# Fused attention and mixture-of-experts layer: first table in three steps, three low parts of weights on GpSimd, small blocks scattered later, alternate values in other PSUM banks

### What is the reference?

```python
# S = 4096 tokens, D = 256, H = 512, E = 8 experts, top 2
x = x + attn(layernorm(x))                 # causal, one head of width D
#   Q, K, V = x @ Wq.T, x @ Wk.T, x @ Wv.T
#   out = softmax(mask(Q @ K.T / sqrt(D))) @ V @ Wo.T
x = x + moe(layernorm(x))
#   logits = x @ Wg ; top-2 of softmax, renormalised
#   h = relu(x @ W1[e] + b1[e]) ; y = h @ W2[e] + b2[e]
#   out = sum over the two chosen experts of score * y
```

### What does the change do?

- The transpose of the fourth pair (j = 3) goes from step 6 to step 3.
- The low part of one w1 job (n = 7, the last) and of two w2 jobs (n = 4 and 5) is computed by GpSimd, not VectorE. The w2 ones also run one step earlier in their engine's order.
- GpSimd still prepares the rows of blocks 0 and 1 where it did (steps 12 and 17), but scatters them in steps 24 and 26.
- The values of pairs j = 5, 7, 9, ..., 15 go to banks 3 and 4 of PSUM, which hold attention outputs of the small blocks before that and of block 15 later; those of the others stay in banks 6 and 7. A value product waits for the one before it in its own banks only.
- The first table (about 15 small operations in a chain on VectorE) stood in one step (145); it is now in three pieces in steps 145, 146 and 147.

```diff
-T_STEP = [None, None, 0] + [p + 4 for p in range(2, NP2 - 1)]
+T_STEP = [None, None, 0, 3] + [p + 4 for p in range(3, NP2 - 1)]
...
+W1_POOL, W2_POOL = (E - 1,), (E - 2 - 2, E - 1 - 2)
...
-        ps_x, ps_v, ps_r = ps[:, 5, :], ps[:, 6:8, 0:WW], ps[:, 7, :]
+        v_apart = [V_STEP[j] is not None and OUT_STEP[BIG - 1] < V_STEP[j] and j % 2 == 1 for j in range(NP2)]
+        assert V_STEP[-1] < PV_STEP[first(BIG)]
+        ps_v = [ps[:, 3:5, 0:WW] if a else ps[:, 6:8, 0:WW] for a in v_apart]
+        ps_x, ps_r = ps[:, 5, :], ps[:, 7, :]
...
             def values(j):
                 p = SEQ[j]
                 pe.wait_ge(xt_done, j + 1)
-                if j > 0:
-                    pe.wait_ge(v_done, j)
-                take(r_bank, (v_done, j + 1))
+                before = [i for i in range(j) if v_apart[i] == v_apart[j]]
+                if before:
+                    pe.wait_ge(v_done, before[-1] + 1)
+                if v_apart[j]:
+                    pe.wait_ge(logit_ready, BIG)
+                else:
+                    take(r_bank, (v_done, j + 1))
...
+            def first_tiles():
                 tiles_of(0, 0.0)
+
+            def first_experts():
                 V.tensor_copy(full[:, 0], cnt[:, 2])
                 link(V.tensor_tensor_scan(full[:, 1], ones_e[:], cnt[:, 2], 0.0, ALU.mult, ALU.add))
...
+            def first_rows():
                 link(V.tensor_reduce(tab_c[:, 2:3], past[:, 1], AX.X, ALU.add))
...
                     if k == TAB:
-                        first_table()
+                        first_tiles()
+                if s == R_STEP[TAB] + 2:
+                    first_experts()
+                if s == R_STEP[TAB] + 3:
+                    first_rows()
...
                 for n in at_step(W1_STEP, s - W1_WAIT):
-                    w1_low(n)
+                    if n not in W1_POOL:
+                        w1_low(n)
                 for n in at_step(W2_STEP[:E - W2_LATE], s - W2_WAIT - 1):
-                    w2_low(n)
+                    if n not in W2_POOL:
+                        w2_low(n)
...
+            def w2_low(n):
+                e, place, _ = W2_JOBS[n]
+                pool.wait_ge(w2_hi_done, n + 1)
+                pool.wait_ge(w2_done, n)
+                apart(pool)
+                G.tensor_tensor(w2_lo[:, place, 0:HC * D], w2_lo[:, place, 0:HC * D].bitcast(F32),
+                                w2_hi[:, place, 0:HC * D].bitcast(F32), ALU.subtract).then_inc(w2_done, 1)
...
                 for b in at_step(R_STEP, s - 1):
                     prepare_rows(b)
-                    if b != NP2 - 4:
+                    if BIG <= b != NP2 - 4:
                         scatter(b)
+                for b in range(BIG):
+                    if s == V_STEP[-1] + 1 + 2 * b:
+                        scatter(b)
+                for n in W1_POOL:
+                    if s == W1_STEP[n] + W1_WAIT:
+                        w1_low(n)
+                for n in W2_POOL:
+                    if s == W2_STEP[n] + W2_WAIT:
+                        w2_low(n)
```

More of the change, by code:

```diff
@@ L565, in values @@
                 pe.wait_ge(xt_done, j + 1)
-                if j > 0:
-                    pe.wait_ge(v_done, j)
-                take(r_bank, (v_done, j + 1))
+                before = [i for i in range(j) if v_apart[i] == v_apart[j]]
[5 more added lines that the diff above has]
+                    take(r_bank, (v_done, j + 1))
                 for a in range(2):
                     tok = slice((2 * p + a) * P, (2 * p + a + 1) * P)
-                    ins = three(ps_v[:, a],
+                    ins = three(ps_v[j][:, a],
                                 [((xt_hi[:, c, tok], xt_lo[:, c, tok]), (wb_hi[:, c], wb_lo[:, c]))
@@ L636, in weigh_values @@
                     pe.wait_ge(logit_ready, k if k <= BIG else k - 1)
+                    if k in (BIG, BIG + 1):
+                        pe.wait_ge(v_done, NP2)
                     if k == BIG + 1:
-                        pe.wait_ge(v_done, NP2)
                         pe.wait_ge(slots_ready, BIG)
@@ L864, in v_high @@
                 for a in range(2):
-                    nc.scalar.activation(x_logit[:, 2 * p + a], ps_v[:, a, VL:WW], ACT.Copy, scale=x_std[:, j, a:a + 1])
-                copy(v_hi[:, 2 * p:2 * p + 2, 0:VL], ps_v[:, :, 0:VL]).then_inc(v_hi_done, 1)
+                    nc.scalar.activation(x_logit[:, 2 * p + a], ps_v[j][:, a, VL:WW], ACT.Copy, scale=x_std[:, j, a:a + 1])
+                copy(v_hi[:, 2 * p:2 * p + 2, 0:VL], ps_v[j][:, :, 0:VL]).then_inc(v_hi_done, 1)
             def q_high(k):
@@ L1057, in v_low @@
                 dve.wait_ge(v_hi_done, j + 1)
-                low(v_lo[:, 2 * p:2 * p + 2], ps_v[:, :, 0:VL], v_hi[:, 2 * p:2 * p + 2, 0:VL]).then_inc(v_done, 1)
+                low(v_lo[:, 2 * p:2 * p + 2], ps_v[j][:, :, 0:VL], v_hi[:, 2 * p:2 * p + 2, 0:VL]).then_inc(v_done, 1)
             def q_low(k):
@@ L1195, in tiles_of @@
                 link(V.tensor_copy(cnt[:, 2], cnt_i[:]))
-            def first_table():
+            def first_tiles():
                 tiles_of(0, 0.0)
+            def first_experts():
                 V.tensor_copy(full[:, 0], cnt[:, 2])
@@ L1561, in scatter, with w1_low @@
                         scatter_rows(b, k, c)
+            def w1_low(n):
+                e, place, _ = W1_JOBS[n]
+                pool.wait_ge(w1_hi_done, n + 1)
+                pool.wait_ge(w1_done, n)
+                apart(pool)
+                G.tensor_tensor(w1_lo[:, :, place], w1_lo[:, :, place].bitcast(F32), w1_hi[:, :, place].bitcast(F32),
+                                ALU.subtract).then_inc(w1_done, 1)
+            def w2_low(n):
+                e, place, _ = W2_JOBS[n]
+                pool.wait_ge(w2_hi_done, n + 1)
+                pool.wait_ge(w2_done, n)
+                apart(pool)
+                G.tensor_tensor(w2_lo[:, place, 0:HC * D], w2_lo[:, place, 0:HC * D].bitcast(F32),
+                                w2_hi[:, place, 0:HC * D].bitcast(F32), ALU.subtract).then_inc(w2_done, 1)
             def fetch_w1(e):
```

### What does the profiler show before the change?

One profiled execution on the slowest core, in us unless ns is written; L12 is line 12 of the kernel. 1 busy time (PEld: TensorE's weight loads), 2 busy tenths in 40 slices (PEclk: granted clock), 3 DMA queues, 4 the chain that ended last, 5 costly groups with the idle time before them and its releaser, 6 DMA issues.

```text
span 766.5 us, 18177 instructions
## 1 busy us (share of the span) xinstructions
PE 729.3 (95%) x5534; PEld 695.8 (91%) x5535; DVE 562.4 (73%) x1429; ACT 416.6 (54%) x837; POOL 291.1 (38%) x452
## 2 busy tenths in 40 slices
PE   7889899999999999999999999789999999999994
PEld 6788899999999999999999998669988988898994
DVE  3678567787777878778788888967777666666662
ACT  4467656676665766667566665634343343434331
POOL 6245600023040505141251444555656444344444
PEclk9999999999999999999999999999999999999997
DMA  9100202211010111120121422844456554454443
GB/s 302 57 15 29 70 29 83 83 56 44 29 42 24 55 49 36 50 70 29 48 86 36 183 80 83 251 150 76 81 97 129 103 83 72 69 83 74 77 66 40
DMA packets 48302, 59.79 MB, mean 78 GB/s; under 512 B 4960, under 2 KB 41568, under 8 KB 47968
## 3 DMA queue, kind: packets, MB, share of 16 engines
q1 hardware_dynamic: 32752, 37.26, 15.8%
q0 software_dynamic: 14656, 21.00, 14.8%
q10 hardware_dynamic: 816, 0.53, 0.2%
HBM read 32.53 MB, written 26.25 MB: 77 GB/s over the span
## 4 chain that ended last, share of the span: by engine, by line
PE 82%; DVE 8%; issue 3%; ACT 3%; POOL 2%; DMA 0%; DVEq 0%; POOLq 0%; SPq 0%; ACTq 0%
PE ps L542 51%; PE ps L649 8%; PE ps L653 7%; PE ps L651 7%; PE ps L774 4%; PE ps L612 2%; DVE pair_max L1082 1%; DVE ring_lo L1037 1%; DVE ring L1108 1%; POOL xg_rows L1553 1%; PE ps L559 1%; PE ps L626 0%; PE ps L685 0%; DMA start<-in_L_attn_Wk 0%; DVE x L1123 0%
## 5 line engine op out<-in xcount | busy, mean ns | idle before, releaser
L649 PE MATMUL ps<-v_hi,p_hi 128*128 128x266 f32 x528 | 155.3, 294 | 9.4 <-DVE ring_lo L1037 7.6
L1593 POOL DMA_INDIRECT out<-y_sb,xf x71 | 110.7, 1559 | 122.9 <-ACT y_sb L999 58.2
L542 PE MATMUL ps<-q_hi,xt_hi 128*128 128x256 f32 (+1 forms) x544 | 154.8, 284 | 0.0
L542 PE MATMUL ps<-q_lo,xt_hi 128*128 128x256 f32 (+1 forms) x544 | 154.6, 284 | 0.0
L542 PE MATMUL ps<-q_hi,xt_lo 128*128 128x256 f32 (+1 forms) x544 | 154.5, 284 | 0.0
L653 PE MATMUL ps<-v_hi,ring_lo 128*128 128x266 f32 x528 | 151.8, 288 | 0.0
L651 PE MATMUL ps<-v_lo,p_hi 128*128 128x264 f32 x528 | 151.2, 286 | 0.0
L1037 DVE TENSOR_TENSOR ring_lo<-ring,p_hi 128x512 fp32r<-128x512 f32 (+1 forms) x136 | 91.1, 670 | 42.7 <-ACT p_hi L892 42.5
L876 ACT COPY ring<-ps 128x512 f32<-128x512 f32 (+1 forms) x136 | 78.1, 574 | 72.3 <-PE ps L542 72.3
L649 PEld LDWEIGHTS ps<-v_hi,p_hi 128*128 128x128 f32 x528 | 100.5, 190 | 11.9 <-DVE ring_lo L1037 8.9
L542 PEld LDWEIGHTS ps<-q_lo,xt_hi 128*128 128x128 f32 x544 | 104.8, 193 | 0.0
(11 more groups left out here) (209 smaller groups left out, 1672.2 us busy)
## 6 DMA issues: line engine op xcount, KB each, us to landing
xf<-xg_rows SPq DMA_DIRECT2D x71, 130.0 KB, 2.4
w_lo<-in_L_ffn_W SPq DMA_DIRECT2D x16, 512.0 KB, 3.8
x<-in_L_attn_in_features SPq DMA_DIRECT2D x16, 256.0 KB, 2.8
out<-x SPq DMA_DIRECT2D x16, 256.0 KB, 2.3
ring<-in_L_attn_in_features SPq DMA_DIRECT2D x14, 256.0 KB, 6.7
b_sb<-in_L_ffn_b SPq DMA_DIRECT2D x1, 2048.0 KB, 8.6
out<-y_sb,xf POOLq DMA_INDIRECT x71, 3.8
xg_rows<-start POOLq DMA_DIRECT2D x1, 1040.0 KB, 5.9
```

The source lines that it names most:

```text
L542: ins = nc.tensor.matmul(dst, a, b, start=start and k == 0, stop=stop and k == n - 1, skip_group_check=not check)
L649: nc.tensor.matmul(ps_o[k][:, j], hi, v_hi[:, kt], start=i == 0 and n == 0, stop=False, skip_group_check=True)
L1593: G.indirect_dma_start(out=out, out_offset=bass.IndirectOffsetOnAxis(ap=xf[:, u, C_TOK:C_TOK + 1].bitcast(U32), axis=0), in_=y_sb[:, u], i ...
```

### What were the times without the change?

| what | value |
|---|---|
| time, median of 3 runs | 766.02 us (765.07 to 770.14) |
| span of the profiled execution | 766.5 us |
| PE busy (matmul) | 729.3 us, 95% |
| DVE busy | 562.4 us, 73% |
| ACT busy | 416.6 us, 54% |
| POOL busy | 291.1 us, 38% |
| share of the chain that ended last | PE 82%, DVE 8%, issue 3%, ACT 3%, POOL 2% |
| scatter of rows to xg_rows on POOL (L1553) | 64 of 1153 ns |
| low part, ring_lo on DVE (L1037) | 136 of 670 ns |

### Did it help?

Run time went up by 0.86%.

The changed kernel takes 773.74 us (median of 5 runs, 772.04 to 774.42), the kernel before 768.21 us (median of 5, 765.07 to 770.14): a ratio of 1.0086, 95% interval 1.0064 to 1.0108. The forecast was 759.5 us.

The account below looks back on a forecast made before the run. It took TensorE, busy 95% of the span, as the bound. Gains of 5.6 us early and 1.7 late made 7.3: 766.0 to 758.7, with some given back for 759.5 us, between 754.5 and 764.5.

Parts of the forecast that it names:

- The three low parts take 3 x 1.21 us from VectorE.: Near the end of attention: VectorE is rid of this work while TensorE waits 7.6 us for ring_lo; within 1.7 us net.
- The table's chain no longer holds up one step.: Near the end of attention: splitting the first table shortens TensorE's waits for ring_lo; counted within the 1.7 us net.
- The separate banks take most of the 1.9 us of waits for v_lo: 1.: First 100 us: other banks remove most v_lo waits; 1 us counted, as ScalarE and VectorE do the same work in order.
- Later scatter and earlier transpose: 4.6 us.: First 100 us: mask wait gone, 2.6 us; dip around 80 to 100 us mostly gone, about 1.3; earlier transpose, 0.7.
- What is won before the long blocks is kept, since these run on a full TensorE.: Long blocks after the early stage: the 5.6 us won before them is not lost again.
- The rival named: Last attention blocks: GpSimd low parts delay scales and masks, then ScalarE, VectorE and experts; some 769 us, no separate chance given.
- The expert phase stays bound by TensorE.: Expert phase, after attention: TensorE remains its limit; no gain or loss was counted there.
- the second stretch: 470 to 515 us, near the end of attention: low parts on GpSimd and the split table together win 1.7 us net.

### Why was the prediction wrong?

It forecast 759.5 us, 0.9% faster than 766.0; the change makes the kernel 0.86% slower. Two parts near the end of attention cause that. The low parts on GpSimd alone made the kernel 0.50% slower (medians 767.33 to 771.38 us), and the first table in three steps alone 0.40% (767.33 to 769.75 us). The three parts in the first 100 us together gave 0.15% (766.19 us), where 5.6 us, 0.7%, had been counted. These add up to 0.75% of the 0.86%; the rest is within the intervals of the runs. In the traces, measured between matmuls that all kernels have (the transposes of each block's maximum), the changed one loses 3.2 us beside the first two low parts, 3.1 us in the stretch with the table and 1.1 us in the stretch with the third low part; each loss stands in the same place in the kernel that has that part alone (3.2, 2.8 and 1.0 us), and none of them in a kernel without it. The forecast had 1.7 us of gain there.

- **"The three low parts take 3 x 1.21 us from VectorE."** True, and the wrong term: it counted the work taken away, not what the work does at its new place. The three took 2.41, 2.40 and 2.33 us on GpSimd, and a subtract of VectorE that reads two SBUF tiles made no progress meanwhile: 5.57 us in place of 0.69 beside the first two, 2.53 in place of 0.68 beside the third. That is 6.7 us of VectorE lost for 3.6 us saved, on the engine whose ring_lo TensorE was waiting for. With the low parts back on VectorE no such subtract took over 0.75 us, and the kernel was 3.1 us faster than with the whole change. The Trainium skill, "SBUF — State Buffer", section "SBUF: two separate sides", says that VectorE and GpSimd share one pair of SBUF ports as an exclusive lock, held for the whole instruction, which a VectorE operation with two SBUF inputs needs too when the GpSimd operation reads SBUF, and that whichever starts first gets it. The trace agrees with the full block: 4.9 us lost beside 4.8 us of GpSimd work. The part on who starts first can't be read here; by the records the subtract starts 0.25 us ahead of GpSimd's operation, but the subtract before it ends at 454.13 us, only 0.17 us ahead. "GPSIMD Engine Reference", also of the Trainium skill, section "3.1 Elementwise — side-by-side cycle accounting", has an fp32 tensor_tensor add of 2048 elements 1.96 times as long on GpSimd as on VectorE; here a subtract of 1024 takes 2.40 and 1.215 us, 1.98 times.
- **"The table's chain no longer holds up one step."** This was the second wrong step. The chain held up a ring_lo by about 1.7 us (from 469.3 to 471.0 us), but its result was due at a fixed step of TensorE, for which it was 3.4 us early. In three pieces it carried the rest of two steps ahead of it, 3.9 us between the second and the third piece alone; with the split alone the waits for ring_lo fell by 1.7 us (7.6 to 5.9), as hoped, but TensorE waited 4.4 us for the table, at the head of its queue, with scores behind it that needed no table. The prediction asked what each operation delays, and not by when its own result is wanted.
- **"The separate banks take most of the 1.9 us of waits for v_lo: 1."** Wrong in its sign. These waits went, but the diff puts a wait for the output of block 1 in their place, since banks 3 and 4 hold it until then, and that comes 3.6 us after the v_lo. TensorE idles 4.2 us, and the granted clock is 0.71 in the ten us behind it. The banks alone made the kernel 0.58% slower (766.35 to 771.10 us). A gain put at 1 us was a loss of 4.4 us alone, part of it because the wait for the masks, behind scatters that stay early there, grew from 2.6 to 4.2 us. With the two other early parts it was a loss of some 1.8 us: a ratio of 0.9985 with the banks, 0.9962 without.
- **Later scatter and earlier transpose: 4.6 us.** The mechanism held for the scatter: with these two alone the kernel took 763.49 us for 766.35, 2.9 us less (1.3 to 4.5), the wait of 2.6 us for the masks was gone, and the clock from 80 to 100 us was 1.00, not 0.91. The size was 1.6 times too large; at the rank products, one of which had waited for the masks, waits for v_lo grew from 0.5 to 1.6 us. Whether the earlier transpose is worth its 0.7 us is not shown, as it was never timed without the scatter.
- **"What is won before the long blocks is kept, since these run on a full TensorE."** This held. From the transpose of a block's maximum near 103 us to the one near 454 us the kernel before, the changed one and each of the six kernels between them take 350.5 us, however early or late they come to it.
- **The rival named was low parts that delay the scales and masks of the last blocks on GpSimd, 769 us.** It had the right part of the change and the wrong path. GpSimd idles ahead of the scale that follows the last low part, 2.8 us before the change and 2.3 us after it, until VectorE's statistics are there; what came late was VectorE, stopped in its subtracts.
- **The expert phase stays bound by TensorE.** This held: from the first transpose of h to the end it takes 263.6 us before (502.9 to 766.5) and 261.9 us after (510.6 to 772.5). The difference is no gain of the change: the other kernels take 261.7 to 263.8 us. TensorE was busy 97% of it in both (249.6 of 257 us and 247.6 of 255).

The step that failed is thus the second stretch, put at 1.7 us of gain: it left out what the low parts do to VectorE from GpSimd, and when TensorE wants the table. Together these cost 7.4 us of the traces. The banks' gain of 1 us failed as well, but the early parts as a whole did not slow the kernel.

What is not settled: how much of the low parts' cost would stay if they stood beside VectorE operations with one SBUF input. No run tried that.

### What carries over to other kernels?

An operation with two SBUF inputs that is moved from VectorE to GpSimd may stop VectorE while it runs: count its time on GpSimd against the VectorE subtracts with two SBUF inputs beside it (here 6.7 us lost for 3.6 us saved). Before a chain is broken up to let other work through, look up which in-order engine waits for its last result, and at which step; and before a buffer is swapped to be rid of a short wait, read when the new one comes free. Small gains and losses in different stretches are told apart by landmarks that both traces share, each measured from the one before it: read from the start of the trace, the changed kernel's late start of 1.9 us hid a gain of 1.6 us. Inside one stretch even landmarks do not help: that the first 100 us held a gain of 2.9 us and a loss of some 1.8 was found only by runs with the parts taken singly.

### What did the runs show of the hardware?

The VectorE subtract stayed stopped across two GpSimd operations that ran back to back (454.30 to 456.71 and 456.66 to 459.06 us) and was not let in between them, in both kernels that had them: 5.57 us each time. And two waits of TensorE cost more than their length: behind the 4.2 us wait that ends at 60 us, 24 matmuls took 5.6 us in place of 3.2 (granted clock 0.71 from 60 to 70 us), and behind the 4.4 us wait for the table the granted clock was 0.72 from 480 to 490 us. Not all idle time does that: from 484 to 500 us of the kernel before TensorE was busy 12.0 us of 16 at a granted clock of 1.00.
